# Output projection jobs moved two units behind the turns they read, in a fused attention and MLP block

**Profiler page.** How to read it: one execution, slowest core, us unless ns; L and a number is a source line. 1 busy time by engine, 2 the same in 40 slices (tenths; PEclk the granted TensorE clock), 3 DMA queues, 4 the chain that set the end, 5 groups by cost and what they waited for, 6 DMA issues and landing times.

```text
span 2183.9 us, 29587 instructions
## 1 busy us (share of the span) xinstructions
PE 2083.2 (95%) x11688; PEld 1728.8 (79%) x11688; DVE 1121.9 (51%) x1951; ACT 1031.1 (47%) x1330; POOL 466.5 (21%) x445
## 2 busy tenths in 40 slices
PE   7799999999999999999986999999999999999998
PEld 4656787787877878778763898989988898889887
DVE  5666777777777777777796233221131312222212
ACT  4365766767667676676676223231221323132311
POOL 3232332333323333233244110101000010101010
PEclk9999999999999999999997999999999999999999
DMA  8453334333343333423541501001020202020100
GB/s 272 124 147 116 105 122 147 101 115 108 120 147 102 114 107 121 150 76 114 196 111 39 174 1 69 8 22 55 1 77 1 77 1 77 1 77 1 53 3 22
DMA packets 106442, 189.55 MB, mean 87 GB/s; under 512 B 23000, under 2 KB 23000, under 8 KB 105792
## 3 DMA queue, kind: packets, MB, share of 16 engines
q1 hardware_dynamic: 102064, 173.77, 25.2%
q0 software_dynamic: 2080, 6.79, 1.1%
q10 hardware_dynamic: 2160, 7.10, 1.0%
HBM read 130.39 MB, written 56.70 MB: 86 GB/s over the span
## 4 chain that ended last, share of the span: by engine, by line
PE 77%; DVE 8%; issue 5%; ACT 3%; DMA 3%; POOL 3%; SPq 1%; ACTq 0%; POOLq 0%
PE mm L1478 29%; PE pv L1796 9%; PE pv L1644 6%; PE sct L1799 6%; PE scs L1799 6%; PE mm L1508 4%; PE mm L1540 4%; PE scs L1550 4%; PE sct L1694 3%; DMA ks<-qk_scr 2%; DVE rowneg L1162 2%; DVE e_lo L1316 1%; PE mm L469 1%; PE pv L1654 1%; SPq L508 1%
## 5 line engine op out<-in xcount | busy, mean ns | idle before, releaser
L1162 DVE TENSOR_REDUCE rowneg<-scs 128x1 f32<-128x512 f32 x512 | 347.1, 684 | 229.4 <-PE scs L1550 229.2
L1402 DVE TENSOR_TENSOR h_lo<-g_f,h_hi 128x512 fp32r<-128x512 f32 x144 | 105.0, 729 | 687.4 <-ACT h_hi L1103 687.4
L1100 ACT ACTIVATE g_f<-mm,b_sb 128x512 f32<-128x512 f32 x144 | 99.0, 688 | 668.8 <-PE mm L1478 668.8
L1036 ACT ACTIVATE e_f<-sct 128x1024 f32<-128x1024 f32 x256 | 260.5, 1018 | 127.2 <-PE sct L1694 124.4
L824 POOL TENSOR_TENSOR e_lo<-e_f,e_hi 128x512 fp32r<-128x512 f32 x128 | 168.2, 1314 | 692.2 <-ACT e_hi L1044 692.1
L1478 PE MATMUL mm<-z_hi,w_hi 128*128 128x512 f32 x720 | 285.2, 396 | 2.5 <-DVE z_lo L1309 2.0
L1478 PE MATMUL mm<-z_lo,w_hi 128*128 128x512 f32 x720 | 284.2, 395 | 0.0
L1796 PE MATMUL pv<-w_piece,h_hi 128*128 128x256 f32 x1024 | 278.0, 281 | 0.3 <-DVE h_lo L1402 0.3
L1044 ACT ACTIVATE e_hi<-e_f 128x1024 fp32r<-128x1024 f32 x256 | 271.0, 1058 | 7.2
L1316 DVE TENSOR_TENSOR e_lo<-e_f,e_hi 128x1024 fp32r<-128x1024 f32 (+1 forms) x256 | 258.7, 1010 | 8.3 <-ACT e_hi L1044 8.3
L1550 PE MATMUL scs<-ks,qs 108*128 108x512 f32 x512 | 222.2, 437 | 24.4 <-DVE rowneg L1162 19.0
(11 more groups left out here) (192 smaller groups left out, 4277.3 us busy)
## 6 DMA issues: line engine op xcount, KB each, us to landing
qk_scr<-dense SPq DMA_DIRECT2D x72, 512.0 KB, 3.1
qs<-qk_scr SPq DMA_DIRECT2D x192, 144.0 KB
ks<-qk_scr SPq DMA_DIRECT2D x192, 144.0 KB
xt<-in_x SPq DMA_DIRECT2D x32, 288.0 KB, 4.0
xn<-x SPq DMA_DIRECT2D x32, 288.0 KB, 6.7
xr<-x SPq DMA_DIRECT2D x32, 288.0 KB, 5.8
out_x<-xr SPq DMA_DIRECT2D x32, 288.0 KB, 2.1
res<-in_x SPq DMA_DIRECT2D x28, 288.0 KB, 6.7
```

The lines of the kernel that those rows point to most:

```text
L1036: act.activation(e_f[:, unit % 2, :].rearrange("p (k t) -> p k t", k=2), sct[:, :, :], ACT.Exp, scale=SCALE).then_inc(sct_free, 1)
L1162: dve.tensor_reduce(rowneg[:, t, q * HQ + i:q * HQ + i + 1], scs[:, tile % 2, :], AX_X, ALU.max, negate=True).then_inc(scs_free, 1)
L1402: dve.tensor_tensor(h_lo[:, j % 2, :], g_f[:, j % 2, :], f32(h_hi[:, j % 2, :]), ALU.subtract).then_inc(s["h_done"], 1)
```

**Old kernel.**

| | before |
|---|---|
| time, median of 3 (lowest, highest) | 2178.98 us (2176.16, 2180.5) |
| profiled execution: its time, its span | 2185.64 us, 2183.9 us |
| TensorE busy | 2083.2 us (95%) |
| VectorE busy | 1121.9 us (51%) |
| ScalarE busy | 1031.1 us (47%) |
| GpSimd busy | 466.5 us (21%) |
| mean granted TensorE clock | 0.982 |

**Task.**

```python
mods = (silu(c) @ ada_w + ada_b)[:, None, :]
m0, m1, m2, m3, m4, m5 = split(mods, 6, axis=-1)
y = layer_norm(x) * (1.0 + m1) + m0
x = x + m2 * attention(y, qkv_w, qkv_b, out_w, out_b)   # softmax(q k^T / 6) v, then @ out_w + out_b
y = layer_norm(x) * (1.0 + m4) + m3
y = gelu(y @ w1 + b1)                                   # 576 -> 2304, tanh form
x = x + m5 * (y @ w2 + b2)
```

**Patch.** The table moves: the third turn T of the next input from unit 7 to 6 and the fourth from 8 to 7; the output jobs Y from units 6, 7, 9, 10 to 7, 8, 10, 12; the second XT from 12 to 13 and the third X from 10 to 12. A Y waits for its X first, and for its XT only ahead of its last two matmuls, which read the tail. Two of the four normalisations of the input after next move from units 30 and 31 into units 0 and 2 of the next batch. In the last batch GpSimd and not ScalarE issues the w1 loads, spread over units 4 to 12; GpSimd adds its bias two units later; VectorE and not GpSimd scales the last two heads; the split of the first w2 piece comes after the output products; and the transfer of the last maxima rows is issued ahead of a store.

```diff
--- before.py
+++ after.py
@@ -77,7 +77,7 @@
     return ap.bitcast(F32)
 
 
-S_UNITS = (5, 6, 10, 12, 14, 15, 18, 20, 22, 26)
+S_UNITS = (5, 8, 10, 12, 14, 15, 18, 20, 22, 26)
 
 
 def unit_jobs(kind):
@@ -88,7 +88,7 @@
     def put(unit, *job):
         jobs[unit].append(job)
 
-    turns, chunks, values = (4, 5, 7, 8, 9), (11, 13, 16, 19, 23, 25, 27, 29), (17, 21, 24, 28)
+    turns, chunks, values = (4, 5, 6, 7, 9), (11, 13, 16, 19, 23, 25, 27, 29), (17, 21, 24, 28)
     if kind == "first":
         put(0, "P", 0, NC - 2)
         put(1, "V", 0, 1, 1)
@@ -105,10 +105,10 @@
                 put(unit, "T", k)
     if kind != "first":
         put(5, "XT", 0)
-        put(12, "XT", 1)
-        for n, unit in enumerate((6, 7, 9, 10, 14, 15, 18, 20)):
+        put(13, "XT", 1)
+        for n, unit in enumerate((7, 8, 10, 12, 14, 15, 18, 20)):
             put(unit, "Y", n // 2, n % 2)
-        for t, unit in enumerate((3, 8, 10, 15)):
+        for t, unit in enumerate((3, 8, 12, 15)):
             put(unit, "X", t)
     if kind == "first":
         for n, unit in enumerate(S_UNITS):
@@ -182,7 +182,8 @@
 PIECE_UNITS = (7, 9, 10, 14, 16, 17, 19, 21, 22, 23)
 N_W1 = len(W1_PIECES)
 PIECE_CHUNKS = (1, 5, 9, 13)
-LN_NEXT = {18: (0,), 22: (1,), 25: (2,), 26: (3,)}, {29: (0,), 30: (1, 2), 31: (3,)}
+LN_NEXT = {18: (0,), 22: (1,), 25: (2,), 26: (3,)}, {28: (0,), 30: (1,)}
+LN_LATE = {0: (2,), 2: (3,)}
 
 
 class Uses:
@@ -634,10 +635,10 @@
                 load_res(b - 1, 3)
                 store_res(b - 1, 2)
             if kind == "last":
+                neg_rows(b, 3)
                 store_res(b - 1, 3)
                 sp.wait_ge(yb_done, b * 2 * NT + 1)
                 load_m2(b)
-                neg_rows(b, 3)
                 sp.wait_ge(sct_full, b * UN + 24 + 1)
                 load_x1(0)
             else:
@@ -786,6 +787,14 @@
             pool.wait_ge(o_done, b * H + h + 1)
             pool.tensor_tensor(attn[:, :, h * HD:(h + 1) * HD], o_sum[:, h % NO, :, :],
                                rden[:, h % NO, :, :].to_broadcast([P, NT, HD]), ALU.mult).then_inc(attn_done, 1)
+
+        def load_w1(k):
+            pool.dma_start(raw_w1[:, k, :], w1[k * P:(k + 1) * P, :]).then_inc(w1_in[k], 16)
+
+        def load_w1_tail(half):
+            cols = slice(half * E // 2, (half + 1) * E // 2)
+            pool.dma_start(raw_tail[0:TAIL, :], w1[4 * P:D, cols]).then_inc(tail_in[half], 16)
+            pool.dma_start(raw_tail[TAIL:P, :], w1[4 * P:D, cols]).then_inc(tail_in[half], 16)
 
         def scale_bias(b):
 
@@ -856,16 +865,25 @@
                 if kind == "last" and unit == 27:
                     inverse_deviation(1, sems_b["var_done"], sems_b["rstd_done"])
                 if kind == "last":
-                    if unit == 22:
+                    if unit == 4:
+                        for i in range(2):
+                            pool.wait_ge(dense_out[i], slot_writes(b, NC - 1 - i) + 16)
+                        pool.wait_ge(mm_full, uses.full(("V", 0, 1, NT - 1)))
+                        load_w1_tail(0)
+                    if unit in (5, 6, 8, 12):
+                        load_w1((5, 6, 8, 12).index(unit))
+                    if unit == 10:
+                        pool.wait_ge(sems_b["w_lo"], 1)
+                        pool.wait_ge(sems_b["w_hi"], 1)
+                        load_w1_tail(1)
+                    if unit == 24:
                         scale_bias(b)
-                    if 23 <= unit < 23 + NT:
-                        t = unit - 23
+                    if 25 <= unit < 25 + NT:
+                        t = unit - 25
                         if t == 0:
                             pool.wait_ge(xr_in, 64)
                         add_bias(b, t, xt[:, t, :])
             if kind == "last":
-                normalise_head(b, H - 2)
-                normalise_head(b, H - 1)
                 for t in range(NT):
                     add_output(b, t, xt[:, t, :])
 
@@ -996,14 +1014,6 @@
             act.wait_ge(sems_b["ztmp_done"], b * NK + k + 1)
             act.activation(z_hi[:, k, :], g_f[:, k % 2, :], ACT.Copy).then_inc(sems_b["zhi_done"], 1)
 
-        def load_w1(k):
-            act.dma_start(raw_w1[:, k, :], w1[k * P:(k + 1) * P, :]).then_inc(w1_in[k], 16)
-
-        def load_w1_tail(half):
-            cols = slice(half * E // 2, (half + 1) * E // 2)
-            act.dma_start(raw_tail[0:TAIL, :], w1[4 * P:D, cols]).then_inc(tail_in[half], 16)
-            act.dma_start(raw_tail[TAIL:P, :], w1[4 * P:D, cols]).then_inc(tail_in[half], 16)
-
         def piece_high(n):
 
             if n < N_W1:
@@ -1055,16 +1065,6 @@
                     head_out(b - 1, H - 1)
                 if unit % 2 == 0 and unit >= 2:
                     head_out(b, unit // 2 - 1)
-                if kind == "last" and unit == 4:
-
-                    for i in range(2):
-                        act.wait_ge(dense_out[i], slot_writes(b, NC - 1 - i) + 16)
-                    load_w1_tail(0)
-                    for k in range(NK - 1):
-                        load_w1(k)
-                if kind == "last" and unit == 9:
-                    act.wait_ge(sems_b["w_lo"], 1)
-                    load_w1_tail(1)
                 if kind == "last" and unit in PIECE_UNITS:
                     piece_high(PIECE_UNITS.index(unit))
             if kind != "last":
@@ -1348,6 +1348,9 @@
                 if unit % 2 == 0 and unit >= 4:
                     norm(b, unit // 2 - 2)
                 maximum(tiles[:1])
+                if kind == "mid":
+                    for t in LN_LATE.get(unit, ()):
+                        normalise(b + 1, xt, rstd_done, xhat_done, t)
                 if kind != "last" and ln:
                     for t in LN_NEXT[0].get(unit, ()):
                         moments_of(b + 2, xt, xn_in, chain, var_done, t)
@@ -1364,11 +1367,21 @@
                 maximum(tiles[1:])
             if kind != "last":
                 return
+            def scale_head(h):
+
+                dve.wait_ge(attn_done, b * H + H - 2)
+                dve.wait_ge(rden_done, b * H + h + 1)
+                dve.wait_ge(o_done, b * H + h + 1)
+                dve.tensor_tensor(attn[:, :, h * HD:(h + 1) * HD], o_sum[:, h % NO, :, :],
+                                  rden[:, h % NO, :, :].to_broadcast([P, NT, HD]), ALU.mult).then_inc(attn_done, 1)
+
             low_half(b * UN + UN - 1, 1)
             norm(b, H - 2)
+            scale_head(H - 2)
             for k in range(NK):
                 z_low(0, k)
             norm(b, H - 1)
+            scale_head(H - 1)
 
             def transposed_low(t):
                 for n, (lo, hi) in enumerate(((0, 4), (4, 5))):
@@ -1378,12 +1391,12 @@
 
             transposed_low(0)
             transposed_low(1)
-            piece_low(N_W1)
             for t in range(NT):
                 for half in range(2):
                     times_m2(b, ("O", t, half), uses)
                 if t + 2 < NT:
                     transposed_low(t + 2)
+            piece_low(N_W1)
 
         body(0, "first")
         for b in range(1, B - 2):
@@ -1527,7 +1540,7 @@
                 last = turn(pe, mm[bank][:, n * P:(n + 1) * P], attn[:, t, :], k)
             last.then_inc(mm_full, 1)
 
-        def output(job, uses, hi, lo, hi_tail, lo_tail):
+        def output(job, uses, hi, lo, hi_tail, lo_tail, tail=None):
 
             half = job[2]
             bank = uses.bank(job)
@@ -1539,6 +1552,8 @@
                 for lhs, rhs in ((hi, wo_hi), (hi, wo_lo), (lo, wo_hi)):
                     pe.matmul(acc, lhs[:, k, :], rhs[:, k, cols], start=(n == 0), stop=False)
                     n += 1
+            if tail is not None:
+                pe.wait_ge(xl_done, tail)
             pe.matmul(acc, hi_tail, wo_hi[:, 4, cols], start=False, stop=False)
             pe.matmul(acc, lo_tail, wo_hi[:, 4, cols], start=False, stop=True).then_inc(mm_full, 1)
 
@@ -1720,9 +1735,9 @@
                         turn_attn(job, uses)
                     elif job[0] == "Y":
                         t = job[1]
-                        last_x = max(X_ORDER.index(("X", t)), X_ORDER.index(("XT", t // 2)))
-                        pe.wait_ge(xl_done, (b - 1) * len(X_ORDER) + last_x + 1)
-                        output(job, uses, ax_hi, ax_lo, axt_hi[:, t % 2, :], axt_lo[:, t % 2, :])
+                        turned = [(b - 1) * len(X_ORDER) + X_ORDER.index(x) + 1 for x in (("X", t), ("XT", t // 2))]
+                        pe.wait_ge(xl_done, turned[0])
+                        output(job, uses, ax_hi, ax_lo, axt_hi[:, t % 2, :], axt_lo[:, t % 2, :], max(turned))
                 for job in JOBS[kind].get(unit + 1, ()):
                     if job in EARLY[kind]:
                         project(b + job[1], job[1], job[2], uses, 0)
```

**After the run.** About level: a run takes 0.31% less time than it did.

| | before | after |
|---|---|---|
| time, median of 17 runs each (lowest, highest) | 2179.66 us (2173.26, 2184.72) | 2172.91 us (2167.8, 2176.28) |
| ratio after/before | | 0.9969, 95% interval 0.9961 to 0.9978 |
| profiled execution: its time, its span | 2185.64 us, 2183.9 us | 2176.28 us, 2174.1 us |
| mean granted TensorE clock | 0.982 | 0.985 |

The account below looks back on a forecast made before the run. TensorE was taken to bound the attention phase. Gains of 9 us (middle batches), 4 us (last batch's loads) and 3 us (its end) made 16 us off 2178.98, so 2163 us, range 2150 to 2176 us.

Parts of the forecast that it names:

- the prediction's idea: Around TensorE's wait in units 5 to 7, a lowered granted clock (0.86, then 0.71) loses about 1.7 us more.
- Wait and low clock cost 3.2 us a batch; half, 9 us, comes back.: Middle batches, units 5 to 7: wait for the tail plus low clock cost 19 us over six; about 9 us returns.
- The two moved normalisations help little.: Middle batches: the two moved normalisations add little to the 9 us expected back; no size of their own.
- No more loads in front of an exponential gives 4 us: Last batch: ScalarE no longer issues six weight loads ahead of an exponential, and loads are spread; 4 us back.
- the end of the last batch gives 3 us: End of last batch: waits for GpSimd's heads (2.8 us) and on the resid_tmp product (2.4 us); 3 of 5.2 us back.
- TensorE waited 5.8 us for the row of maxima, mostly there: Last batch, stretch of the weight loads: most of TensorE's 5.8 us wait for maxima was placed there, supporting 4 us.
- GpSimd sums that come later cost nothing, since their readers have slack.: Output jobs and GpSimd sums moved later were claimed to cost 0 us, their readers having slack.
- The strongest way to the other side: Unit 6 idles longer, low clock costs 2 us more in each of six batches; about 2184 us; chance of slower 0.06.

Follow-up runs that it names:

- a second comparison: The changed kernel run again unchanged, against the kernel before: 2174.1 us (2172.25 to 2175.83, 10 runs), ratio 0.9977 (0.9967 to 0.9988).

**Why the prediction was right in direction and too large.**

The measured gain is 6.75 us (2179.66 to 2172.91 us), the predicted one was 16 us (2178.98 to 2163 us); 2172.91 lies in the range of 2150 to 2176. The step that failed is the largest term, 9 us for the wait and the low clock in the middle batches, which gained about 2 us.

**The main cause of the measured gain** is the last attention batch's unit 6. There the output job stood ahead of the job that turns the row maxima and waited for its tail, and the scores of unit 8 waited for the maxima rows behind both. With the output job in unit 7 the maxima were read out 4.3 us earlier (28.1 instead of 32.4 us into the batch), and the stretch from unit 6 to 7 took 3.5 instead of 8.2 us. With all edits of the last batch undone, and only the table, the tail awaited last and the norms changed, a kernel cut to attention and one MLP batch took 1338.71 us, the full change 1338.58, the kernel before 1346.34. These parts carry the gain: 4.9 us from the last batch on and 2.5 us in the six middle batches, by the traces. That the output job's move is what counts in unit 6 is read from the chain of waits; no run moved it alone.

**The low clock in the last batch** is part of this cause, and there the prediction's idea holds. The output job's 14 matmuls took 3.5 us in unit 6, where the granted clock averaged 0.58, and 2.0 us in a middle batch at 1.00. The clock was low in this unit in all three traces with the old table and in none of six with the new one. The prediction had charged it to the middle batches.

**"Wait and low clock cost 3.2 us a batch; half, 9 us, comes back."** This term failed: the six middle batches gained about 2 us (811.3 and 811.5 us before, 808.4 to 809.6 us in six traces with the new table). Two steps in it were wrong. The low clock (0.86, 0.71) was read off one batch of one execution and charged to six. In that trace three of the six had it at this place, and they took 817.6 us. Two other traces of the same attention code had the same 8.8 us of waits and took 811.5 and 811.3 us, with the clock at 1.00 throughout. And the wait itself did not go: per batch, units 0 to 15 are 0.05 us apart between the two kernels, since what units 6, 9 and 11 lost in length came back in units 7, 8, 10, 12 and 13, with 6.3 us of waits now in the maxima jobs. The prediction had expected half of the loss to stay; of the wait, all of it stayed.

**"The two moved normalisations help little."** Wrong in its place: they are what the middle batches gained. One normalisation less in front of a low part that TensorE waits for is 0.49 us in unit 31, in five of the six batches, 2.5 us in all; by the two cut kernels the table took up to 0.27 us a batch of that back. No run moved the norms alone.

**"No more loads in front of an exponential gives 4 us", "the end of the last batch gives 3 us".** Each local gain was real, the sum was not: units 0 to 6 took 23.6 instead of 26.0 us, and the way from unit 31 to the first MLP product 36.8 instead of 41.8, with the resid_tmp wait gone and that for the heads left (2.6 us after 2.8). Against them, units 7 to 12 took 3.5 us more and units 12 to 22 2.2 us more than with the last batch's edits undone, and the first down product of the MLP waited 3.1 us instead of 0.3. The MLP's first GELU waits for the last stored sum of the attention phase, so products that started earlier only waited later. That sum took 3.60 us beside the w2 split that had been moved next to it; with the split held back it took 1.4 us, and the kernel 1337.8 us. The two terms make 7 us, and the last batch gained 4.9. That these lie near each other is luck, since the gain came from the table and not from the edits that were priced.

**"TensorE waited 5.8 us for the row of maxima, mostly there", in the stretch of the loads.** This was misread. Of the 5.8 us, 1.7 stood in that stretch (1080 to 1100 us) and 4.0 at 1160 us, for the last maxima rows, whose transfer stood behind a store. The change issues it first, and that wait is gone; the one in the stretch of the loads is 2.4 us now. There it was the table that shortened the way to the transfer: with the loads still on ScalarE the scores of unit 8 came 4.5 us earlier.

**"GpSimd sums that come later cost nothing, since their readers have slack."** False. With the edits of the last batch, units 22 to 27 became 5.0 us shorter and units 27 to 31 3.9 us longer. With the sums alone back in their old units this turned round (5.1 us longer, 3.8 us shorter), and the time was 1338.08 us, no different. The slack of their readers does not matter, but what stands behind and beside the sums does. Early, GpSimd stood idle for 7.96 us for the load of the bias, with its share of the exponentials' low part behind, and TensorE waited 5.6 us for that. Late, the sums ran beside VectorE's normalisations, two of which took 3.26 us instead of 1.07, and TensorE waited 4.5 us for VectorE's low part behind them.

**The strongest way to the other side**, a longer idle stretch with a low clock in unit 6, did not occur: six traces of kernels with the new table have 808.4 to 809.6 us for the six middle batches.

Open: units 7 to 12 and 12 to 22 gave back 5.7 us to the last batch's edits, and most of it goes with the granted clock there (0.86 and 0.92). In a second execution of the changed kernel units 7 to 12 took 21.4 us at a clock of 1.00, against 20.7 us with the edits undone. In that execution units 12 to 22 took 41.5 us at 0.96, 1.7 us of it a wait in unit 14; with the sums early they took 38.3 us at 1.00, against 38.1. Whether these edits bring on the low clock, or it fell so by chance, isn't shown. In the two traces each, the kernel before had one and three MLP batches at a slower pace of matmuls (120.0 us instead of 118.8 us a batch at full clock), and the changed kernel four and four; that is too few to say whether the program plays a part. If it did, the changed kernel would lose some us of its gain by it, at 1.3 us a batch; the cut kernels, with one MLP batch, differ by 7.8 us and the whole ones by 6.75, or by 4.7 in a second comparison.

**What to carry to other kernels.**

Read a wait from what stands behind it: the same output job ahead of the same maxima job cost nothing that stayed in six batches and 4.7 us in the seventh, where a transfer behind it was awaited. Place a wait by its time, too: a total over the whole span doesn't say in which stretch its largest part stood. Before a low clock is charged to a wait, look at the same place in the other batches and in a second execution. When a load, a sum or a split is moved, ask what it then stands in front of in its own queue, and what runs beside it.

**What the runs showed of the hardware.**

- A 128x576 GpSimd sum took 3.60 us while VectorE subtracted two 128x2304 SBUF tiles (2.55 us), and 1.43 us alone: 2.2 us more. The Trainium skill, SBUF — State Buffer, section "SBUF: two separate sides", calls the port pair of the two engines an exclusive lock, held for the whole instruction also by a VectorE operation with two SBUF inputs. By that rule the sum, which began 0.22 us after the split, would wait an estimated 2.3 us; the 2.2 us of the trace agree.
- TensorE has two cadences for one unchanged stream of matmuls at full clock: from the first to the last of 24 down products it takes 2.98 or 3.05 us. One held for a whole MLP batch and could change at the next; a batch takes 118.8 or 120.0 us. Two executions of one program had them in different batches.
- With the same idle stretch (2.53 of 4 us busy), the granted clock was 0.86 in that window and 0.71 in the next in one execution, and stayed at 1.00 in two others (2.53 and 2.51 us busy). The six middle batches took 817.6 us in the one and 811.3 and 811.5 us in the others.
- Two VectorE normalisations of 128x576 took 3.26 us while GpSimd added 128x576 tiles, and 1.07 us without it.
